# One unit in plain float32 instead of two, expert 0's weights split first, and x2 split in three parts

## The chip, the core and the metric

The kernel runs on one core of a Trainium2 chip. The core has TensorE (PE, matmuls; its weight loads have a row of their own, PEld), VectorE (DVE), ScalarE (ACT), GpSimd (POOL) and SyncE (SP, which issues DMAs). Each works through its own list of instructions in order; semaphores tie the lists together. The metric is the time of one execution in microseconds (us); lower is better.

## The reference

x holds 32 batches of 32 tokens of 128 features, cond 32 rows of 128. Two recurrent layers, a mixture of four experts with a shared one, and a modulated linear layer are each added to x.

```python
h = tanh(xW_t + h @ Wh)                    # per token t, from h0 = cond
x = x + rnn(x, cond, L0...)                # x1
x = x + rnn(x, cond, L1...)                # x2
gate = f(mean of x2 over tokens, cond)     # per batch and expert, two of four experts kept
y_e = gelu(x2 @ ew1[e] + eb1[e]) @ ew2[e] + eb2[e]
x = x2 + sum_e w[b, e] * mask_e * y_e + gelu(x2 @ sw1 + sb1) @ sw2 + sb2
x = x + (x * ys) @ weight * d
```

The hidden width of an expert is 512, four times 128. All of it is float32.

## The kernel before, in words

Everything is kept transposed: 128 features on the partitions, 1024 columns, 32 per token. A *quad* is four tokens, 128 columns.

The work of the experts is a list of twelve units, each an expert (or SHARED) and a range of tokens, UNITS. The first five are SHARED 0 to 4, expert 0 tokens 0 to 8, SHARED 4 to 16, expert 3 tokens 0 to 16, SHARED 16 to 32. A unit has four blocks, one for each 128 of the hidden 512, so unit 1 is blocks 4 to 7 and unit 4 begins with block 16. `up(k)` multiplies x2 by the block's part of the first weights into PSUM, `gelu(k)` on ACT makes `hid` of it, `down(k)` multiplies `hid` by the second weights and adds up over the four blocks.

A product is made in one of two ways. In *plain* blocks (the first PLAIN_UNITS units and the last one) one float32 matmul, which the trace shows as two passes. In all others both factors are split into a rounded part (`_hi`, fp32r) and the rest (`_lo`), and three matmuls are made: hi*hi, lo*hi, hi*lo. Each splitting is two VectorE instructions, a CAST for `_hi` and a subtraction (TENSOR_TENSOR) for `_lo`: of x2 (lines 447 and 449), of the weights (383 and 385 of the first, 390 and 392 of the second) and of `hid` (464 and 468).

All engines walk one loop of steps, s. Steps 0 to 31 do the first recurrence (PE line 677, tanh on ACT line 310), steps 6 to 37 the second (LAG = 6, lines 694 and 314). Block k's `up` stands in step 11 + 2k and its `down` in step 18 + 2k. On VectorE `x1_piece` makes x1 at the end of each quad of the first recurrence, `x2_quad` x2 of each quad of the second (steps 9, 13, ..., 37); behind quads 2, 4 and 7 a sum over tokens for the gate follows (line 453). SPLIT_STEP says in which step the weights of an expert are split, SPLIT_ORDER in which order. `gate_sums` (step 38, lines 516 to 519) makes the gate's input `agg`; PE's gate logits (line 815) stand in step 43, right behind `up(16)`, and wait for `agg`. The waits of `up` for x2 and weights stand at the first block of a unit, ahead of all three matmuls.

Of the kernel before, what the change touches and what calls it, by code (L numbers as in the profile page):

```python
# [5 lines left out]
B, T, D, H, E = 32, 32, 128, 512, 4  # L6
N = B * T
P = 128
NB = H // P
HEAD, WRIST = T // 3, 2 * (T // 3)  # L10
# [3 lines left out]
SHARED = E  # L14


LAG = 6
# [25 lines left out]
WEIGHT_ORDER = [SHARED, 0, 3, 1, 2]  # L43

X_CHUNKS = [(0, 1, 0, None), (1, 2, 1, 1), (2, 4, 2, 3), (4, 8, 0, 5)]
SPLIT_ORDER = [SHARED, 3, 1, 0, 2]
SPLIT_STEP = {SHARED: (12, 14), 3: (18, 20), 1: (24, 26), 0: (28, 30), 2: (32, 34)}


WARM_START, WARM_WAIT = 7, 2  # L50
WARM_STEP = [2] * 2 + [1] * 14
SMALL_END = FILL0 + 2 * AHEAD + 1
PSUM_FROM = 15
PLAIN_UNITS = 2
PLAIN = PLAIN_UNITS * NB


# [3 lines left out]
def build(nc, x, cond, wx0, wh0, b0, wx1, wh1, b1, gate_w, gate_b, time_w, time_b,  # L61
          ew1, eb1, ew2, eb2, sw1, sb1, sw2, sb2, w3, out):
    f32, f32r, i32, bf16 = mybir.dt.float32, mybir.dt.float32r, mybir.dt.int32, mybir.dt.bfloat16
    ALU, ACT, AX = mybir.AluOpType, mybir.ActivationFunctionType, mybir.AxisListType
    ctx = ExitStack()
    with ctx:
# [16 lines left out]
        x2T = sb("x2T", [P, N])  # L83
# [35 lines left out]
        sums = sb("sums", [P, 3, B])  # L119
# [36 lines left out]
        x1_ready, x2_sum, x2_top, x2_ready = sem("x1_ready"), sem("x2_sum"), sem("x2_top"), sem("x2_ready")  # L156
# [4 lines left out]
        gate_step, agg_ready, logit_ps = sem("gate_step"), sem("agg_ready"), sem("logit_ps")  # L161
# [196 lines left out]
        def _(dve):  # L358
# [52 lines left out]
            def mod_out():  # L411
                dve.wait_ge(mod_ps, 1)
                chained(nc.vector.tensor_tensor(mod[:], y_ps[1][0:B, 0:2 * E], timeb_sb[:], ALU.add))
                nc.vector.tensor_scalar(mod[:, 0:E], mod[:, 0:E], 1.0, None, ALU.add).then_inc(mod_ready, 1)
# [23 lines left out]
            def x2_quad(q):  # L438
                t0, t1 = q * G, q * G + G
                cols = slice(t0 * B, t1 * B)  # L440
                dve.wait_ge(tanh2_done, t1)
                dve.wait_ge(x1_ready, q + 1)
                nc.vector.tensor_tensor(x2T[:, cols].rearrange("p (t b) -> p t b", b=B),
                                        x1T[:, cols].rearrange("p (t b) -> p t b", b=B),
                                        h2[:, t0 + 1:t1 + 1, :], ALU.add).then_inc(x2_sum, 1)
                dve.wait_ge(x2_sum, q + 1)
                nc.vector.tensor_copy(x2_hi[:, cols], x2T[:, cols]).then_inc(x2_top, 1)
                dve.wait_ge(x2_top, q + 1)
                nc.vector.tensor_tensor(x2_lo[:, cols], x2T[:, cols], x2_hi[:, cols].bitcast(f32),
                                        ALU.subtract).then_inc(x2_ready, 1)  # L450
                for i, (a, b) in enumerate(((0, HEAD), (HEAD, WRIST), (WRIST, T))):
                    if t0 < b <= t1:
                        nc.vector.tensor_reduce(sums[:, i, :], x2T[:, a * B:b * B].rearrange("p (t b) -> p b t", b=B),
                                                AX.X, ALU.add).then_inc(gate_step, 1)

            def hidden_split(k):
                n = block(k)[3]
# [126 lines left out]
            for s in range(ALL_STEPS):  # L584
                if s < STEPS:
                    if x1_at(s) is not None:
                        x1_piece(x1_at(s))
                    if x2_at(s) is not None:
                        x2_quad(x2_at(s))
                for c, (_, _, _, at) in enumerate(X_CHUNKS):  # L590
                    if s == at:
                        tokens_out(c)
                if s == 6:
                    dve.wait_ge(list_ps, 1)
                    nc.vector.tensor_copy(bias_col[:], hid_ps[3][:, 64:64 + NROWS]).then_inc(bias_col_ready, 1)
                if s == 3:
                    demod_inputs()
                if s == 7:
                    demod_guess()
                if s in range(8, 8 + NEWTON):  # L600
                    demod_newton(s - 8)
                if s == 11:
                    gate_inputs()
                if s == 15:
                    mod_out()
                for e in SPLIT_ORDER:
                    if SPLIT_STEP[e][0] == s:
                        split_up(e)
                    if SPLIT_STEP[e][1] == s:
                        split_down(e)  # L610
                if slot(s)[0] is not None:
                    hidden_split(slot(s)[0])
                if unit_end(s) in shared_units:
                    shared_unit(unit_end(s))
                if unit_end(s) in late_units:
                    late_unit(unit_end(s))
                if s == GATE_STEP - 1:
                    gate_sums()
                if s == GATE_LOGITS + 1:
                    gate_logits()  # L620
                if s == GATE_LOGITS + 4:
                    gate_ranks()
                if s == GATE_LOGITS + 7:
                    gate_exp()
                if s == GATE_LOGITS + 10:
                    gate_weights()
                if s == GATE_SPREAD:
                    dve.wait_ge(wbc_ps, 1)
                    nc.vector.tensor_copy(w_bc[:].rearrange("p e b -> p (e b)"), rnn_ps[1][:, 0:E * B]).then_inc(w_ready, 1)  # L629
                for g, (_, _, _, before) in enumerate(GROUPS):  # L630
                    if s == (ALL_STEPS - before if g < len(GROUPS) - 1 else ALL_STEPS - 1):
                        last_layer(g)

        @blk.tensor
        def _(pe):
# [61 lines left out]
            def up(k):  # L697
                e, j, c0, n = block(k)
                if k % NB == 0:
                    quads = (UNITS[k // NB][2] + G - 1) // G  # L700
                    if plain(k):
                        pe.wait_ge(up_in[e], 16)
                        pe.wait_ge(x2_sum, quads)
                    else:
                        pe.wait_ge(up_ready, weight_rank[e] + 1)
                        pe.wait_ge(x2_ready, quads)
                if k >= HPS:
                    if k - HPS < PSUM_FROM:
                        pe.wait_ge(hid_act, k - HPS + 1)
                    else:  # L710
                        pe.wait_ge(hid_ready, k - HPS - PLAIN + 1)
                w = slice(j * P, (j + 1) * P)
                o = hid_ps[k % HPS][:, 0:n]
                if plain(k):
                    nc.tensor.matmul(o, up_raw[:, e, w], x2T[:, c0:c0 + n], start=True, stop=True).then_inc(hid_mm, 1)  # L715
                    return
                nc.tensor.matmul(o, up_hi[:, e, w], x2_hi[:, c0:c0 + n], start=True, stop=False)  # L717
                nc.tensor.matmul(o, up_hi[:, e, w], x2_lo[:, c0:c0 + n], start=False, stop=False)  # L718
                nc.tensor.matmul(o, up_lo[:, e, w], x2_hi[:, c0:c0 + n], start=False, stop=True).then_inc(hid_mm, 1)  # L719
# [129 lines left out]
```

## Time and profile before

| | us |
|---|---|
| three runs | 94.50 (median), 94.25, 94.94 |
| the profiled execution | 95.11 |
| its span, first to last instruction | 93.3 |
| outside the span | 1.8 |

Busy in that span: PE 86.2 us, PE weight loads 71.1, VectorE 64.2, ScalarE 59.4, GpSimd 17.0. The span is what the trace shows; a change of the span is a change of the time, as far as the 1.8 us outside it stay. A start in the timeline that is later than the end of the instruction before it on the same engine is idle time; gaps from about 0.15 us up are marked in brackets with the engine that ended them. Instructions of one engine overlap a little, so what one takes of its engine is the distance from its start to the next start.

### The profile page before, as it was taken

What the parts mean: (1) busy time and instruction counts of PE and PEld (TensorE: products, weight loads), DVE (VectorE), ACT (ScalarE), POOL (GpSimd) and SP (SyncE); (2) the same over time, 40 slices, a digit from 0 to 9 for tenths busy, and PEclk for the clock granted to TensorE, in tenths of its full rate; (3) what the DMA queues carried; (4) which work ended last, traced back from release to release, by engine and by line L of the source; (5) the groups of instructions that cost most, each with busy time, mean ns of one, the idle gap of its engine ahead of it and who ended that gap; (6) DMA issues with size and microseconds to landing.
All of it is one profiled execution on the core that took longest, in us unless ns stands there. A gap on an engine that the chain in (4) does not pass through costs nothing.

```text
span 93.3 us, 1583 instructions
## 1 busy us (share of the span) xinstructions
PE 86.2 (92%) x501; PEld 71.1 (76%) x501; DVE 64.2 (69%) x176; ACT 59.4 (64%) x146; POOL 17.0 (18%) x30
## 2 busy tenths in 40 slices
PE   5999999999999999999989999999999999999900
PEld 1265677888999998778778888788888889999700
DVE  0021648996986899999999589865565857569820
ACT  0504245777777667744758998899989989943000
POOL 4870000000000000000000000079550231970000
PEclk9999999999999999999999999999999999999997
DMA  0594999300000000000000000000000000000221
GB/s 11 163 196 144 247 323 341 91 0 0 0 4 4 0 7 0 0 0 0 0 0 0 0 0 7 0 0 0 4 0 0 0 0 0 0 11 4 80 85 56
DMA packets 6247, 4.14 MB, mean 44 GB/s; under 512 B 516, under 2 KB 5567, under 8 KB 6239
## 3 DMA queue, kind: packets, MB, share of 16 engines
q1 hardware_dynamic: 5862, 3.82, 14.5%
q0 software_dynamic: 192, 0.14, 0.6%
q10 hardware_dynamic: 184, 0.08, 0.3%
q8 instruction: 4, 0.07, 0.3%
q14 instruction: 5, 0.03, 0.1%
HBM read 3.52 MB, written 0.52 MB: 43 GB/s over the span
## 4 chain that ended last, share of the span: by engine, by line
PE 83%; DVE 4%; DMA 3%; ACT 3%; ACTq 1%; issue 1%; DVEq 0%
PE hid_ps L717 8%; PE rnn_ps L677 8%; PE y_ps L742 8%; PE y_ps L744 7%; PE y_ps L743 7%; PE hid_ps L718 7%; PE hid_ps L719 7%; PE rnn_ps L694 7%; PE y_ps L638 5%; PE hid_ps L715 5%; PE y_ps L738 4%; DMA cond_tok<-in_L_cond_b 3%; PE rnn_ps L671 3%; PE rnn_ps L688 3%; PE rnn_ps L755 1%; ACT hid L324 1%
## 5 line engine op out<-in xcount | busy, mean ns | idle before, releaser
L468 DVE TENSOR_TENSOR hid_lo<-hid_ps,hid_hi 128x512 fp32r<-128x512 f32 (+3 forms) x29 | 17.3, 605 | 9.3 <-ACT hid_hi L329 9.0
L324 ACT ACTIVATE hid_ps<-hid_ps,bias_col 128x512 f32<-128x512 f32 (+3 forms) x29 | 17.2, 595 | 3.3 <-PE hid_ps L719 2.1
L310 ACT ACTIVATE h<-rnn_ps,cond_col 128x32 f32<-128x32 f32 x32 | 9.2, 287 | 11.2 <-PE rnn_ps L677 11.1
L329 ACT ACTIVATE hid_hi<-hid_ps 128x512 fp32r<-128x512 f32 (+3 forms) x29 | 15.5, 534 | 0.9
L742 PE MATMUL y_ps<-hid_hi,dn_hi 128*128 128x512 f32 (+3 forms) x36 | 13.6, 378 | 0.0
L717 PE MATMUL hid_ps<-x_hi,up_hi 128*128 128x512 f32 (+3 forms) x36 | 13.5, 375 | 0.0
L324 ACT ACTIVATE hid<-hid_ps,bias_col 128x128 f32<-128x128 f32 (+4 forms) x19 | 9.5, 498 | 6.2 <-PE hid_ps L715 3.1
L718 PE MATMUL hid_ps<-x_lo,up_hi 128*128 128x512 f32 (+3 forms) x36 | 12.9, 360 | 0.0
L743 PE MATMUL y_ps<-hid_hi,dn_lo 128*128 128x512 f32 (+3 forms) x36 | 12.9, 359 | 0.0
L719 PE MATMUL hid_ps<-x_hi,up_lo 128*128 128x512 f32 (+3 forms) x36 | 12.9, 359 | 0.0
L744 PE MATMUL y_ps<-hid_lo,dn_hi 128*128 128x512 f32 (+3 forms) x36 | 12.9, 358 | 0.0
L677 PEld LDWEIGHTS rnn_ps<-h,wh_sb 128*128 128x128 f32 x64 | 10.2, 194 | 3.5 <-ACT h L310 2.7
L694 PE MATMUL rnn_ps<-h,wh_sb 128*128 128x32 f32 x64 | 11.7, 265 | 0.4 <-ACT h L314 0.4
L638 PE MATMUL y_ps<-warm_src 128*128 128x512 bf16 x27 | 10.8, 466 | 1.1 <-DVE warm_src L359 1.1
L677 PE MATMUL rnn_ps<-h,wh_sb 128*128 128x32 f32 x64 | 11.3, 259 | 0.5 <-ACT h L310 0.5
L694 PEld LDWEIGHTS rnn_ps<-h,wh_sb 128*128 128x128 f32 x64 | 9.7, 190 | 1.6 <-ACT h L314 1.2
L314 ACT ACTIVATE h<-rnn_ps,cond_col 128x32 f32<-128x32 f32 x32 | 9.2, 288 | 1.8 <-PE rnn_ps L694 1.5
L275 POOL TENSOR_TENSOR w_ys<-w_bc,ysT 128x32 f32<-128x32 f32 x1 | 0.3, 253 | 54.7 <-DVE w_bc L629 54.7
L270 POOL TENSOR_TENSOR mix<-mix,wy 128x512 f32<-128x512 f32 (+2 forms) x5 | 5.8, 1151 | 10.5 <-DVE wy L500 7.0
L717 PEld LDWEIGHTS hid_ps<-x_hi,up_hi 128*128 128x128 f32 x36 | 6.8, 188 | 1.0
L742 PEld LDWEIGHTS y_ps<-hid_hi,dn_hi 128*128 128x128 f32 x36 | 6.8, 188 | 0.9
L718 PEld LDWEIGHTS hid_ps<-x_lo,up_hi 128*128 128x128 f32 x36 | 6.8, 188 | 0.9
(132 smaller groups left out, 137.8 us busy)
## 6 DMA issues: line engine op xcount, KB each, us to landing
up_raw<-in_L_cond_ew SPq DMA_DIRECT2D x4, 256.0 KB, 6.1
dn_raw<-in_L_cond_ew SPq DMA_DIRECT2D x4, 256.0 KB, 5.9
out<-o_sb SPq DMA_DIRECT2D x7, 64.0 KB
x_tok<-in_x SPq DMA_DIRECT2D x4, 96.0 KB, 2.9
up_raw<-in_L_cond_sw SPq DMA_DIRECT2D x1, 256.0 KB, 2.8
dn_raw<-in_L_cond_sw SPq DMA_DIRECT2D x1, 256.0 KB, 3.2
x_tok<-in_x SPq DMA_DIRECT2D x2, 64.0 KB
wh_sb<-in_L_cond_Wh SPq DMA_DIRECT2D x2, 64.0 KB, 2.9
```

Of the source, the lines that this page charges most:

```text
L324: nc.scalar.activation(gelu_out(k, n), hid_ps[k % HPS][:, 0:n], ACT.Gelu_apprx_tanh, bias=bias_col[:, e * NB + j:e * NB + j + 1]).then_inc ...
L329: nc.scalar.activation(hid_hi[:, k % HB, 0:n], gelu_out(k, n), ACT.Identity).then_inc(hid_top_act, 1)
L468: nc.vector.tensor_tensor(hid_lo[:, k % HB, 0:n], gelu_out(k, n), hid_hi[:, k % HB, 0:n].bitcast(f32), ALU.subtract).then_inc(hid_ready, 1)
L638: nc.tensor.matmul(into[:].rearrange("p (r c) -> p r c", c=P), warm_src[:], warm_src[:].rearrange("p (r c) -> p r c", r=1).broadcast_to([P ...
L677: nc.tensor.matmul(rnn_view(0)[:, t % G, :], wh0_sb[:], h1[:, t, :], start=False, stop=True, skip_group_check=True).then_inc(pre1_ready, 1)
L694: nc.tensor.matmul(rnn_view(1)[:, t % G, :], wh1_sb[:], h2[:, t, :], start=False, stop=True, skip_group_check=True).then_inc(pre2_ready, 1)
L717: nc.tensor.matmul(o, up_hi[:, e, w], x2_hi[:, c0:c0 + n], start=True, stop=False)
L718: nc.tensor.matmul(o, up_hi[:, e, w], x2_lo[:, c0:c0 + n], start=False, stop=False)
L719: nc.tensor.matmul(o, up_lo[:, e, w], x2_hi[:, c0:c0 + n], start=False, stop=True).then_inc(hid_mm, 1)
L742: nc.tensor.matmul(o, dn_hi[:, e, j, :], h_hi, start=j == 0, stop=False)
L743: nc.tensor.matmul(o, dn_lo[:, e, j, :], h_hi, start=False, stop=False)
L744: last = nc.tensor.matmul(o, dn_hi[:, e, j, :], h_lo, start=False, stop=j == NB - 1)
```

## The change

PLAIN_UNITS goes from 2 to 1: unit 1, blocks 4 to 7 with 256 columns, is made from split values. So expert 0's weights, which were split fourth, are split first, and SHARED, 3, 1 and 2 follow some steps later than before. The splitting of x2 is taken out of `x2_quad`: quads 0 and 1 are rounded in step 16 and their rest is made in step 17, quads 2 and 3 in steps 22 and 23, quads 4 to 7 in steps 38 and 39. The wait of `up` on `x2_ready` counts parts instead of quads.

```diff
-SPLIT_ORDER = [SHARED, 3, 1, 0, 2]
-SPLIT_STEP = {SHARED: (12, 14), 3: (18, 20), 1: (24, 26), 0: (28, 30), 2: (32, 34)}
+SPLIT_ORDER = [0, SHARED, 3, 1, 2]
+SPLIT_STEP = {0: (12, 15), SHARED: (19, 21), 3: (25, 27), 1: (29, 31), 2: (33, 35)}
+X2_PARTS = [(0, 2, LAG + 10), (2, 4, LAG + 16), (4, 8, LAG + 32)]
...
-PLAIN_UNITS = 2
+PLAIN_UNITS = 1
...
-                dve.wait_ge(x2_sum, q + 1)
+                for i, (a, b) in enumerate(((0, HEAD), (HEAD, WRIST), (WRIST, T))):
+                    if t0 < b <= t1:
+                        dve.wait_ge(x2_sum, q + 1)
+                        nc.vector.tensor_reduce(sums[:, i, :], x2T[:, a * B:b * B].rearrange("p (t b) -> p b t", b=B),
+                                                AX.X, ALU.add).then_inc(gate_step, 1)
+
+            def x2_round(h):
+                q0, q1, _ = X2_PARTS[h]
+                cols = slice(q0 * P, q1 * P)
+                dve.wait_ge(x2_sum, q1)
                 nc.vector.tensor_copy(x2_hi[:, cols], x2T[:, cols]).then_inc(x2_top, 1)
-                dve.wait_ge(x2_top, q + 1)
+
+            def x2_rest(h):
+                q0, q1, _ = X2_PARTS[h]
+                cols = slice(q0 * P, q1 * P)
+                dve.wait_ge(x2_top, h + 1)
                 nc.vector.tensor_tensor(x2_lo[:, cols], x2T[:, cols], x2_hi[:, cols].bitcast(f32),
                                         ALU.subtract).then_inc(x2_ready, 1)
...
+                for h, (_, _, at) in enumerate(X2_PARTS):
+                    if s == at:
+                        x2_round(h)
+                    if s == at + 1:
+                        x2_rest(h)
...
-                        pe.wait_ge(x2_ready, quads)
+                        pe.wait_ge(x2_ready, 1 + sum(1 for _, q1, _ in X2_PARTS if q1 < quads))
```

VectorE's list around the gate sums, before, from quad 7 of x2 (step 37) on; `x_hi` and `x_lo` are the parts of x2, and what stands in brackets is what an instruction waits for:

```order
L443 TENSOR_TENSOR x2T<-x1T,h 128x128 [waits x1_ready,tanh2_done]
L447 CAST x_hi<-x2T 128x128 [waits x2_sum]
L449 TENSOR_TENSOR x_lo<-x2T,x_hi 128x128 [waits x2_top]
L453 TENSOR_REDUCE sums<-x2T 128x32
L464 CAST hid_hi<-hid 128x512 [waits down_done,hid_act]
L468 TENSOR_TENSOR hid_lo<-hid,hid_hi 128x512 [waits hid_top]
L516 TENSOR_TENSOR agg<-sums 128x32 [waits gate_step]
L517 TENSOR_TENSOR agg<-sums 128x32
L519 TENSOR_TENSOR agg<-agg,sums 128x32 [waits agg_ready]
```

The same place in the changed kernel:

```order
L446 TENSOR_TENSOR x2T<-x1T,h 128x128 [waits x1_ready,tanh2_done]
L452 TENSOR_REDUCE sums<-x2T 128x32 [waits x2_sum]
L476 CAST hid_hi<-hid 128x512 [waits down_done,hid_act]
L480 TENSOR_TENSOR hid_lo<-hid,hid_hi 128x512 [waits hid_top]
L459 CAST x_hi<-x2T 128x512 [waits x2_sum]
L528 TENSOR_TENSOR agg<-sums 128x32 [waits gate_step]
L529 TENSOR_TENSOR agg<-sums 128x32
L531 TENSOR_TENSOR agg<-agg,sums 128x32 [waits agg_ready]
L465 TENSOR_TENSOR x_lo<-x2T,x_hi 128x512 [waits x2_top]
```

The last `x_lo`, which stood fourth from the splitting of quad 7, has moved behind block 13's split and the three gate sums.

PE's list at the place that waits for it, in the changed kernel: block 16's `up` (step 43) and the gate logits behind it. In the kernel before it reads the same, with its own line numbers.

```order
L734 MATMUL hid_ps0<-x2_hi,up_hi 128x512 [waits hid_act,x2_ready,up_ready]
L735 MATMUL hid_ps0<-x2_lo,up_hi 128x512
L736 MATMUL hid_ps0<-x2_hi,up_lo 128x512
L832 MATMUL rnn_ps0<-gatew_sb,agg 32x4 [waits agg_ready]
L832 MATMUL rnn_ps0<-gatew_sb,agg 32x4 x2
L759 MATMUL y_ps1<-hid_hi,dn_hi 128x512 [waits hid_ready]
```

On PE nothing moved here; what `x2_ready` stands for has.

VectorE's list from quad 4 of x2 (step 25) to the x1 of quad 6 (step 27), before:

```order
L443 TENSOR_TENSOR x2T<-x1T,h 128x128
L447 CAST x_hi<-x2T 128x128
L449 TENSOR_TENSOR x_lo<-x2T,x_hi 128x128
L453 TENSOR_REDUCE sums<-x2T 128x32
L390 CAST dn_hi<-dn_raw 128x512
L392 TENSOR_TENSOR dn_lo<-dn_raw,dn_hi 128x512
L434 TENSOR_TENSOR x1T<-xT,h 128x128
```

And changed:

```order
L446 TENSOR_TENSOR x2T<-x1T,h 128x128
L452 TENSOR_REDUCE sums<-x2T 128x32
L386 CAST up_hi<-up_raw 128x512
L388 TENSOR_TENSOR up_lo<-up_raw,up_hi 128x512
L476 CAST hid_hi<-hid 128x256
L480 TENSOR_TENSOR hid_lo<-hid,hid_hi 128x256
L437 TENSOR_TENSOR x1T<-xT,h 128x128
```

The pair for x2 is gone, a split of block 7's `hid` (128x256) has come, and the split of weights is that of expert 3's first weights, where expert 1's second ones stood.

## Rows read from the trace of the kernel before

**Rows 1.** Stretches of the span: busy time and count by engine, granted clock.

```profile
core 0: us, PE busy (x) PEld busy (x) DVE busy (x) ACT busy (x) POOL busy (x), PEclk, DMA share, GB/s
30.50:46.60 16.10, 15.74 (x95) 13.35 (x93) 15.31 (x39) 10.48 (x29) 0.00 (x0) 1.00 0.01 1
48.00:60.00 12.00, 12.00 (x61) 10.04 (x60) 10.00 (x36) 10.22 (x21) 0.00 (x0) 1.00 0.01 1
```

**Rows 2.** Timeline of PE around the gate logits: start, length, instruction.

```profile
45.92 0.39 PE L717 MATMUL hid_ps<-x_hi,up_hi 128*128 128x512 f32 x1
...
47.04 0.35 PE L815 MATMUL rnn_ps<-gatew_sb,agg 128*32 128x4 f32 x6 [0.27 <-DVE agg L519]
47.33 0.50 PE L742 MATMUL y_ps<-hid_hi,dn_hi 128*128 128x512 f32 x1
...
48.12 0.39 PE L717 MATMUL hid_ps<-x_hi,up_hi 128*128 128x512 f32 x1
```

**Rows 3.** Timeline of PE, a plain and a split `up` with what follows.

```profile
24.32 0.68 PE L715 MATMUL hid_ps<-x2T,up_raw 128*128 128x256 f32 x2
24.84 0.38 PE L671 MATMUL rnn_ps<-xT,wx_sb 128*128 128x128 f32 x2
...
31.98 0.42 PE L717 MATMUL hid_ps<-x_hi,up_hi 128*128 128x384 f32 x1
...
32.58 0.38 PE L671 MATMUL rnn_ps<-xT,wx_sb 128*128 128x128 f32 x2
```

**Rows 4.** Timeline of VectorE, from quad 3 of x2 to the gate sums.

```profile
26.78 0.28 DVE L443 TENSOR_TENSOR x2T<-x1T,h 128x128 f32<-128x128 f32 x1
...
29.71 0.35 DVE L475 SCALAR_TENSOR_TENSOR mix<-y_ps,bias_col,x2T 128x128 f32<-128x128 f32 x1
30.52 0.29 DVE L443 TENSOR_TENSOR x2T<-x1T,h 128x128 f32<-128x128 f32 x1 [0.45 <-ACT h L314]
...
32.99 0.28 DVE L434 TENSOR_TENSOR x1T<-xT,h 128x128 f32<-128x128 f32 x1
33.39 0.36 DVE L464 CAST hid_hi<-hid 128x384 fp32r<-128x384 f32 x1
...
35.33 0.28 DVE L443 TENSOR_TENSOR x2T<-x1T,h 128x128 f32<-128x128 f32 x1
35.65 0.23 DVE L447 CAST x_hi<-x2T 128x128 fp32r<-128x128 f32 x1
...
36.12 0.35 DVE L464 CAST hid_hi<-hid 128x384 fp32r<-128x384 f32 x1
...
36.98 0.42 DVE L390 CAST dn_hi<-dn_raw 128x512 fp32r<-128x512 f32 x1
...
38.05 0.28 DVE L434 TENSOR_TENSOR x1T<-xT,h 128x128 f32<-128x128 f32 x1
38.25 0.35 DVE L464 CAST hid_hi<-hid 128x384 fp32r<-128x384 f32 x1
...
46.58 0.18 DVE L516 TENSOR_TENSOR agg<-sums 128x32 f32<-128x32 f32 x1
...
46.80 0.19 DVE L519 TENSOR_TENSOR agg<-agg,sums 128x32 f32<-128x32 f32 x1
46.91 0.42 DVE L464 CAST hid_hi<-hid 128x512 fp32r<-128x512 f32 x1
```

**Rows 5.** A group by line and shape: busy us, mean ns of one, idle before.

```profile
L468 DVE TENSOR_TENSOR hid_lo<-hid_ps,hid_hi 128x256 fp32r<-128x256 f32 x4 | 1.7, 425 | 1.0 <-ACT hid_hi L329 1.0
```

**Rows 6.** The experts' first weights: ns min/median/max, first and last start; landing.

```profile
L383 DVE CAST up_hi<-up_raw x5: 416/420/423, 18.9 to 39.1; 128x512 fp32r<-128x512 f32 x5
L385 DVE TENSOR_TENSOR up_lo<-up_raw,up_hi x5: 691/693/694, 19.4 to 39.6; 128x512 fp32r<-128x512 f32 x5
L231 SPq DMA_DIRECT2D up_raw<-in_L_cond_ew x4: 499/506/1887, 7.9 to 11.0; - x4
...
DMA to landing us min/median/max: 2.8/5.8/6.9
```

**Rows 7.** A stretch behind PE's last matmul, columns as in rows 1.

```profile
89.00:92.00 3.00, 0.00 (x0) 0.00 (x0) 0.41 (x2) 0.00 (x0) 0.00 (x0) 1.00 0.28 84
```

More of the change, by code:

```diff
@@ L445, in x2_quad @@
                                         h2[:, t0 + 1:t1 + 1, :], ALU.add).then_inc(x2_sum, 1)
-                dve.wait_ge(x2_sum, q + 1)
+                for i, (a, b) in enumerate(((0, HEAD), (HEAD, WRIST), (WRIST, T))):
[7 more added lines that the diff above has]
+                dve.wait_ge(x2_sum, q1)
                 nc.vector.tensor_copy(x2_hi[:, cols], x2T[:, cols]).then_inc(x2_top, 1)
-                dve.wait_ge(x2_top, q + 1)
+            def x2_rest(h):
+                q0, q1, _ = X2_PARTS[h]
+                cols = slice(q0 * P, q1 * P)
+                dve.wait_ge(x2_top, h + 1)
                 nc.vector.tensor_tensor(x2_lo[:, cols], x2T[:, cols], x2_hi[:, cols].bitcast(f32),
                                         ALU.subtract).then_inc(x2_ready, 1)
[L451 to L454, printed above, removed]
             def hidden_split(k):
```

## The prediction

> **What bounds the kernel now.** I read the busy time by stretch first, then the timelines of PE and VectorE around the place where PE waits. Behind 48 us PE is busy without a break [rows 1], so a delay or a gain that PE has there reaches the end whole. Ahead of it, from the recurrences to the gate, VectorE is the fuller engine in the sense that matters: 15.31 us of instructions in 16.10 us [rows 1], and its timeline from 30.52 us on runs on without a marked gap up to the gate sums [rows 4]. The one place where the two meet is the gate: PE ends block 16's `up`, which began at 45.92, and then stands until VectorE's `agg`, 46.80 + 0.19 = 46.99; the logits begin at 47.04 and the next `down` at 47.33 [rows 2, 4]. So the time of before is set by PE up to some 30 us, by VectorE's list from there to 47 us, and by PE again to the end. A change ahead of 47 us is worth what it does to that meeting.
>
> **What PE saves.** Unit 1's eight products of 256 columns change form. A plain one takes 24.84 - 24.32 = 0.52 us of PE between its neighbours; a split one of 384 columns takes 32.58 - 31.98 = 0.60 [rows 3], one of 512 takes 48.12 - 47.33 = 0.79 [rows 2], that is 0.19 for 128 columns, so one of 256 takes about 0.42. Eight times 0.10 is 0.8 us, of which one `down` is beside a wait for ACT's tanh and will not show; some 0.6 us are left by step 43, and PE would come to `up(16)` at 45.92 - 0.6 = 45.3. What becomes of this depends on VectorE.
>
> **What VectorE gets and loses.** Prices, as distance to the next start, from its timeline [rows 4]: a pair (CAST and subtraction) of 128 columns 36.12 - 35.65 = 0.47; of 384 columns 36.98 - 36.12 = 0.86; of 512 columns 38.05 - 36.98 = 1.07; an x1 piece or x2 sum 38.25 - 38.05 = 0.20, but 35.65 - 35.33 = 0.32 where the next instruction waits for its result. No pair of 256 stands in the trace. The three that do are 0.20 apart for each 128 columns, so I take 0.67; its subtraction alone is in the rows with 425 ns, from `hid` in PSUM [rows 5]. Its bounds are the neighbours, 0.47 and 0.86, and it can't be below or above these without breaking a line that three sizes keep.
>
> Over the whole kernel VectorE gets four pairs of 256 for `hid` (+2.7) and loses eight pairs of 128 for x2, for which it gets two of 256 and one of 512 (-3.8 + 2.4): about one us more in all. More weighs what stands where. The old list split 128 columns of x2 at a time as they came. The new one leaves the 512 columns of quads 4 to 7 to the end: rounded in step 38, the rest made in step 39, behind the gate sums. And `up(16)` in step 43, the first block on tokens 16 to 32, waits for that third part. In front of it stand also more weights than before, since SHARED, 3, 1 and 2 come later.
>
> **When the third part is done.** I replay VectorE's list from two points that PE and ACT fix. The x2 sum of quad 3 (26.78) hangs on a tanh of ACT. Up to there the new list is shorter (three splits of weights instead of four, one pair of `hid`, no three small pairs of x2 but one of 256), so VectorE will be there in time and start at about 26.8. From there to the sum of quad 4: the sum 0.20, SHARED's second weights 1.07, block 5's pair 0.67, quads 2 and 3 of x2 0.67, x1 0.20, block 6's pair 0.67, the `mix` of unit 0 at most its 0.35: 3.83 us, 30.6 at most. Before, this sum began at 30.52 and waited 0.45 us for its tanh [rows 4]; that wait is filled now, and the start stays where it was. I take 30.5.
>
> From that start to the gate sums VectorE took 46.58 - 30.52 = 16.06 us before. Changed: four pairs of x2 go, 4 x 0.47 = -1.88; two of the four sums are no longer waited for at once, 2 x 0.12 = -0.24; the hole in front of block 8's pair (33.39 instead of 32.99 + 0.20) closes, -0.20, as VectorE now comes later than ACT there; six halves of weights are split instead of five, +1.07; block 7's pair of 256, +0.67; the CAST of 512 columns of x2, +0.42 [rows 6]; and the gate sums themselves, 46.91 - 46.58 = +0.33, which now stand ahead of what PE wants. That is 16.23 us. So the subtraction of the third part starts at 30.5 + 16.23 = 46.73, takes 0.69 [rows 6] and ends at 47.42. The gate sums before it end at 46.7, 0.3 us earlier than before, but that no longer counts.
>
> **The sum.** PE can begin `up(16)` at 47.42 + 0.05 (the distance from 46.99 to 47.04 at the old wait), 47.47 instead of 45.92: it stands some 2.1 us. With its first weight load not hidden `up(16)` takes 0.79, as the `down` behind the logits did; the logits follow without a wait of their own and take 47.33 - 47.04 = 0.29. The next `down` starts at 48.55 instead of 47.33, **1.22 us later**. Behind it nothing gives any of it back: PE has no gap for the next 12 us [rows 1], and block 14's `hid`, split next on VectorE (47.34 + 1.07 = 48.4), is there well before its `down`, some 50 us. All of PE's saving of 0.6 us goes into the wait. On the profiled execution that is 95.11 + 1.22 = 96.3, on the median of the runs, which lies 0.6 below it, 94.5 + 1.22 = **95.7**.
>
> Edits at no cost: expert 0's weights, split first, are issued at 7.9 and land at the latest 6.9 us on, 14.8, while the first split of weights is at 18.9 [rows 6]; the cover is 4 us. Unit 1 needs quads 0 and 1 by step 19, and their rest, in step 17 behind a gate sum, comes about when PE wants it; PE may stand 0.1 or 0.2 us there, which the later wait swallows like any loss of PE ahead of 45.3 + 2.1. The x1 piece of quad 7, late on VectorE behind the new pairs, is near 37.6 and wanted near 38; if it is late, the same wait swallows that too.
>
> The bounds: four pairs of 256 stand in the chain from 26.8 on (blocks 5, 6, 7 and the second part of x2). At 0.47 each the end comes 0.8 earlier, +0.4 us; at 0.86 it comes 0.8 later, +2.0. The middle is what three sizes in a line say, so I keep +0.7 to +1.7 as the forecast's own range, 95.2 to 96.2.
>
> **Rivals.** *VectorE has time to spare after all* (not slower): if the third part is ready when PE comes, the saving shows and the wait for `agg` is gone. That needs the subtraction done by 45.3, two us earlier than my replay; then the `down` behind the logits starts at 45.3 + 0.70 + 0.29 = 46.3 instead of 47.33, 93.5. It decides from 46.2 on: with the third part done by then, 1.2 us before my time, nothing is lost. For it speaks that VectorE's busy time is 0.8 us below the stretch [rows 1], overlaps apart; against it that of this stretch I could find a single hole of 0.20.
>
> *The pairs of 256 are cheap*: as 128 columns each, +0.4 us, 94.9. For it speaks only that the size isn't in the trace; against it the line of three sizes.
>
> *PE's clock falls in the wait.* PE would do the work behind the wait at 1.2 GHz instead of 2.4 for some time, and each us of its matmuls would take two: two us of them at that level make 95.7 + 2 = 97.7. The trace speaks against it: in the three us from 89 to 92, in which PE did nothing, the granted clock was 1.00 [rows 7], 2.4 GHz, and the wait is shorter. The Trainium skill (TensorE: Matmul & The Clock Gate, Part 1) says that the engine's clock is throttled by default and that activity holds it up, so a long wait between matmuls can cost more than itself; by that the change would be worse than the wait alone.
>
> **How the numbers follow.** The forecast has 0.75, the cheap pairs 0.12, time to spare 0.07, the clock 0.06. About 1% of 94.5, 0.95 us, is what can be told from no change here. Of the forecast's own range about a fifth lies below +0.95; with the clock that makes slower 0.66. Same takes that fifth, the cheap pairs and most of the second rival: 0.30. Faster, 0.04, needs VectorE even earlier than that. The range of 8 in 10 leaves out the clock and the bottom of the second rival and adds the runs' own spread of 0.3: 95.0 to 96.6.
>
> **What would show it.** Right: the 128x512 subtraction of x2 on VectorE starts near 46.7 and ends near 47.4; the idle time of PE ahead of block 16's `up` is some two us and is put down to it; the logits behind have no idle time; PE is busy without a break from there, all of it 1.2 us later than before; VectorE has no gap from 27 to 48. A pair of 256 near 0.67, a split `up` of 256 near 0.42. Wrong: a gap on VectorE in that stretch, which would mean that my list waits for ACT somewhere; a granted clock below 1.00 after 47 us; or a PE that comes to `up(16)` later than 47 for another reason.

## The result and the profile after

In five runs of each on one chip the changed kernel took 96.14 us (median; 95.44 to 96.19), the kernel before 94.84 (94.25 to 95.0): ratio 1.0151, 95% interval 1.0109 to 1.0192. The change costs 1.3 us. The profiled execution took 96.19 us (before 95.11), its span 94.4 (93.3). Ratios and their intervals here and below leave out executions that took over 1.5% more than the fastest of the same kernel, while the medians and the lists of single runs include them; the profiled executions of e8 and e9 are such ones.

The two profiled executions don't start alike: the first product with x1T, the input of the second recurrence, starts at 11.62 in the kernel before and at 11.30 in the changed one, because one of the first loads landed earlier. Where times of the two are compared below, 0.32 us are added to those of the changed kernel, and this is said.

The stretches that answer to [rows 1] (busy time and count by engine, granted clock), and two around the gate:

```profile
core 0: us, PE busy (x) PEld busy (x) DVE busy (x) ACT busy (x) POOL busy (x), PEclk, DMA share, GB/s
30.20:46.30 16.10, 14.97 (x96) 13.04 (x94) 15.58 (x38) 10.53 (x29) 0.00 (x0) 1.00 0.00 1
48.00:60.00 12.00, 12.00 (x65) 10.19 (x64) 9.79 (x36) 10.67 (x21) 0.00 (x0) 1.00 0.01 1
45.20:47.20 2.00, 0.47 (x3) 0.10 (x1) 2.00 (x7) 1.01 (x2) 0.00 (x0) 1.00 0.00 0
47.20:50.00 2.80, 2.80 (x16) 2.07 (x17) 2.46 (x5) 1.28 (x3) 0.00 (x0) 1.00 0.00 0
```

Ahead of the gate PE's busy time fell from 15.74 to 14.97 us and VectorE's rose from 15.31 to 15.58. In the two us from 45.20 PE has 0.47 us of work and VectorE 2.00: one engine stands and the other doesn't. The granted clock is 1.00 (2.4 GHz) in all four. Behind 48 us PE is as full as before.

PE around the gate logits, which answers to [rows 2] (start, length, line, instruction, idle time before it):

```profile
45.21 0.40 PE L761 MATMUL y_ps<-hid_lo,dn_hi 128*128 128x512 f32 x1
47.13 0.47 PE L734 MATMUL hid_ps<-x_hi,up_hi 128*128 128x512 f32 x1 [1.53 <-issue]
...
47.99 0.35 PE L832 MATMUL rnn_ps<-gatew_sb,agg 128*32 128x4 f32 x6
48.28 0.50 PE L759 MATMUL y_ps<-hid_hi,dn_hi 128*128 128x512 f32 x1
```

The wait has moved from the logits (0.27 us behind `agg` before) to block 16's `up`, the first instruction of the row at 47.13. From start to start it is 47.13 - 45.21 = 1.92 us where such a matmul takes 0.23, so PE stands some 1.7 us. The logits behind it have no idle time, and the next `down` starts at 48.28; with the 0.32 that is 48.60 against 47.33.

VectorE, which answers to [rows 4] (same columns): a pair of 256 columns, the x2 sum of quad 4, and the last us ahead of the gate.

```profile
27.78 0.29 DVE L476 CAST hid_hi<-hid 128x256 fp32r<-128x256 f32 x1
...
28.44 0.29 DVE L459 CAST x_hi<-x2T 128x256 fp32r<-128x256 f32 x1
...
30.17 0.29 DVE L446 TENSOR_TENSOR x2T<-x1T,h 128x128 f32<-128x128 f32 x1
...
45.68 0.42 DVE L459 CAST x_hi<-x2T 128x512 fp32r<-128x512 f32 x1
46.02 0.18 DVE L528 TENSOR_TENSOR agg<-sums 128x32 f32<-128x32 f32 x1
...
46.24 0.19 DVE L531 TENSOR_TENSOR agg<-agg,sums 128x32 f32<-128x32 f32 x1
46.34 0.68 DVE L465 TENSOR_TENSOR x_lo<-x2T,x_hi 128x512 fp32r<-128x512 f32 x1
```

The third part's subtraction ends at 46.34 + 0.68 = 47.02, and PE's `up` begins 0.11 later. From 26.50 to beyond 49 this timeline has no row with an idle time.

PE's split products of 256 columns and what follows them, which answers to [rows 3]:

```profile
24.18 0.35 PE L734 MATMUL hid_ps<-x_hi,up_hi 128*128 128x256 f32 x1
...
24.61 0.38 PE L688 MATMUL rnn_ps<-xT,wx_sb 128*128 128x128 f32 x2
...
33.12 0.40 PE L694 MATMUL rnn_ps<-h,wh_sb 128*128 128x32 f32 x2
33.36 0.39 PE L711 MATMUL rnn_ps<-h,wh_sb 128*128 128x32 f32 x2
```

A split one takes 24.61 - 24.18 = 0.43 us (0.44 for the three after it) where a plain one took 0.52.

**Where all kernels of this study stand.** Two stretches don't depend on the start: from the first product with x1T to the first matmul of the `down` behind the logits, and from there to the last VectorE instruction (the output's add). Each number is the difference of two starts in the timelines of one profiled execution.

| kernel | x1T product | `down` behind the logits | last add | first stretch | second stretch | ratio of times (95%) |
|---|---|---|---|---|---|---|
| before | 11.62 | 47.33 | 88.92 | 35.71 | 41.59 | |
| changed | 11.30 | 48.28 | 89.84 | 36.98 | 41.56 | 1.0151 (1.0109 to 1.0192) |
| x2 in parts only | 10.54 | 46.44 | 88.00 | 35.90 | 41.56 | 1.0009 (0.9973 to 1.0045) |
| unit and order only | 11.29 | 48.32 | 89.91 | 37.03 | 41.59 | 1.0122 (1.0075 to 1.0169) |
| changed, rest earlier | 10.79 | 47.44 | 88.98 | 36.65 | 41.54 | 1.0071 (1.0037 to 1.0105) |
| changed, two CASTs more | 10.53 | 48.19 | 91.30 | 37.66 | 43.11 | 1.0232 (1.0172 to 1.0292) |
| the same, PE kept at work | 12.78 | 50.44 | 92.00 | 37.66 | 41.56 | 1.0204 (1.0159 to 1.0249) |
| changed, split late | 10.75 | 46.37 | 88.23 | 35.62 | 41.86 | 1.0017 (0.9988 to 1.0046) |
| before, split late | 11.42 | 46.77 | 88.63 | 35.35 | 41.86 | 1.0010 (0.9982 to 1.0037) |
| changed, split late, rest earlier | 10.86 | 46.19 | 88.05 | 35.33 | 41.86 | 0.9997 (0.9959 to 1.0034) |
| changed, split late in gaps, rest earlier | 11.32 | 46.66 | 88.22 | 35.34 | 41.56 | 0.9940 (0.9909 to 0.9971) |
| before, split late in gaps | 11.30 | 46.65 | 88.22 | 35.35 | 41.57 | 0.9964 (0.9930 to 0.9997) |

The change adds 36.98 - 35.71 = 1.27 us to the first stretch and nothing to the second.

### The profile page after: what moved, and what is told of

It is laid out like the page before. It is cut to its first block, busy times and chain, and to the rows that moved or that the text cites. A ratio compares the mean times of both kernels' runs of the same rounds, so it can differ in the third digit from the quotient of the medians.

```text
span 94.4 us, 1601 instructions
## 1 busy us (share of the span) xinstructions
PE 86.0 (91%) x509; PEld 71.5 (76%) x509; DVE 65.1 (69%) x174; ACT 59.5 (63%) x146; POOL 17.0 (18%) x30
## 4 chain that ended last, share of the span: by engine, by line
PE 88%; ACT 3%; issue 2%; DVE 1%; DVEq 0%
PE hid_ps L734 10%; PE y_ps L759 8%; PE y_ps L655 8%; PE hid_ps L735 8%; PE hid_ps L736 8%; PE y_ps L761 8%; PE y_ps L760 8%; PE rnn_ps L694 8%; PE rnn_ps L711 7%; PE rnn_ps L688 3%; PE y_ps L755 3%; PE rnn_ps L705 3%; PE hid_ps L732 2%; PE rnn_ps L772 1%; ACT hid L327 1%
## 5 line engine op out<-in xcount | busy, mean ns | idle before, releaser
L734 PE MATMUL hid_ps<-x_hi,up_hi 128*128 128x512 f32 (+3 forms) x40 | 15.1, 376 | 1.6 <-issue 1.5
L759 PE MATMUL y_ps<-hid_hi,dn_hi 128*128 128x512 f32 (+3 forms) x40 | 15.0, 375 | 0.0
L735 PE MATMUL hid_ps<-x_lo,up_hi 128*128 128x512 f32 (+3 forms) x40 | 14.1, 352 | 0.0
L736 PE MATMUL hid_ps<-x_hi,up_lo 128*128 128x512 f32 (+3 forms) x40 | 14.1, 352 | 0.0
L760 PE MATMUL y_ps<-hid_hi,dn_lo 128*128 128x512 f32 (+3 forms) x40 | 14.0, 351 | 0.0
L761 PE MATMUL y_ps<-hid_lo,dn_hi 128*128 128x512 f32 (+3 forms) x40 | 14.0, 351 | 0.0
L734 PEld LDWEIGHTS hid_ps<-x_hi,up_hi 128*128 128x128 f32 x40 | 7.5, 189 | 3.0 <-issue 1.9
L759 PEld LDWEIGHTS y_ps<-hid_hi,dn_hi 128*128 128x128 f32 x40 | 7.5, 189 | 0.9
L736 PEld LDWEIGHTS hid_ps<-x_hi,up_lo 128*128 128x128 f32 x40 | 7.5, 188 | 0.9
L761 PEld LDWEIGHTS y_ps<-hid_lo,dn_hi 128*128 128x128 f32 x40 | 7.5, 188 | 0.9
```

Source lines behind the costliest of these rows:

```text
L759: nc.tensor.matmul(o, dn_hi[:, e, j, :], h_hi, start=j == 0, stop=False)
L760: nc.tensor.matmul(o, dn_lo[:, e, j, :], h_hi, start=False, stop=False)
L761: last = nc.tensor.matmul(o, dn_hi[:, e, j, :], h_lo, start=False, stop=j == NB - 1)
```

## The experiments

The theory: VectorE's list up to the gate has grown and PE waits there for its end, the third part of x2; what is taken from or added to that list ahead of the hand-over shows one for one. The rivals: the three parts of x2 alone do it, by their late end; or PE's new form of unit 1 and the weights' order do something of their own.

### e1_parts_only: the parts without the unit

Both units plain and the old order of the weights; only x2's three parts stay.

```diff
-SPLIT_ORDER = [0, SHARED, 3, 1, 2]
-SPLIT_STEP = {0: (12, 15), SHARED: (19, 21), 3: (25, 27), 1: (29, 31), 2: (33, 35)}
+SPLIT_ORDER = [SHARED, 3, 1, 0, 2]
+SPLIT_STEP = {SHARED: (12, 14), 3: (18, 20), 1: (24, 26), 0: (28, 30), 2: (32, 34)}
-PLAIN_UNITS = 1
+PLAIN_UNITS = 2
```

Expected:

> The kernel before with x2 split in three parts as in the changed kernel, but unit 1 plain and the weights split in the old order and steps. My theory is that the loss comes from VectorE's whole list ahead of block 16's up (more pairs and more weights in front, then the late third part), so without the new pairs and with expert 0's weights where they were the third part is ready only some 0.4 us after PE comes: up(16) begins near 46.4 instead of 45.92, the logits no longer wait, and the time is 0.0 to +0.4 us against the kernel before. Rival, the parts alone: the third part behind the gate sums costs the same whatever stands in front, and the time is +1.2 us or more.

Measured: 94.90 us in twelve runs, ratio 1.0009 (0.9973 to 1.0045). PE around block 16's `up`:

```profile
45.29 0.47 PE L734 MATMUL hid_ps<-x_hi,up_hi 128*128 128x512 f32 x1 [0.32 <-issue]
```

PE waits at the same place, but 0.32 us and not 1.53: the first stretch is 0.19 longer than before, too little to tell in the runs. The late third part alone doesn't cost the 1.3 us; the time is in the range that I expected, 0.0 to +0.4.

### e2_unit_only: the unit and the order without the parts

The kernel before, with x2 split quad by quad as it was.

```diff
-SPLIT_ORDER = [SHARED, 3, 1, 0, 2]
-SPLIT_STEP = {SHARED: (12, 14), 3: (18, 20), 1: (24, 26), 0: (28, 30), 2: (32, 34)}
+SPLIT_ORDER = [0, SHARED, 3, 1, 2]
+SPLIT_STEP = {0: (12, 15), SHARED: (19, 21), 3: (25, 27), 1: (29, 31), 2: (33, 35)}
-PLAIN_UNITS = 2
+PLAIN_UNITS = 1
```

Expected:

> Unit 1 split and expert 0's weights first as in the changed kernel, but x2 split quad by quad as before. My theory: VectorE's list up to the gate sums gets three half splits, pairs and small pairs more, agg comes near 48.5 instead of 46.99, PE stands at the gate logits instead of at up(16), and the time is +1.2 to +1.8 us against the kernel before, as slow as the changed kernel or slower. Rival, the parts alone: without the parts the loss is gone, and PE's cheaper unit 1 shows as -0.2 to -0.6 us.

Measured: 96.00 us, ratio 1.0122 (1.0075 to 1.0169). PE, and VectorE's last gate sum:

```profile
45.95 0.44 PE L717 MATMUL hid_ps<-x_hi,up_hi 128*128 128x512 f32 x1
...
48.04 0.35 PE L815 MATMUL rnn_ps<-gatew_sb,agg 128*32 128x4 f32 x6 [1.18 <-DVE agg L519]
```

```profile
47.79 0.19 DVE L519 TENSOR_TENSOR agg<-agg,sums 128x32 f32<-128x32 f32 x1
```

Here `up(16)` doesn't wait, since its x2 is ready quad by quad, and the same delay stands at the logits: 1.18 us for `agg`, whose last sum ends at 47.98. The first stretch is 1.32 longer. So the unit and the order lengthen VectorE's list by 1.3 us up to the gate. The parts of x2 shorten it: counted from the start of the kernel before, the last gate sum ends at 47.98 + 0.33 = 48.31 here and at 46.75 in the changed kernel. But they hand their last part over behind it, and the two nearly cancel. Which instruction of PE meets the end of the list is of no account. How much of the 1.3 us is the split unit's and how much the new order's was not measured apart: a split unit 1 needs expert 0's weights early, and no run has the order alone.

### e3_rest_first: the rest a step earlier

```diff
-X2_PARTS = [(0, 2, LAG + 10), (2, 4, LAG + 16), (4, 8, LAG + 32)]
+X2_PARTS = [(0, 2, LAG + 10), (2, 4, LAG + 16), (4, 8, LAG + 31)]
```

The third part's rounding moves ahead of block 13's `hid` and its rest ahead of the gate sums.

Expected:

> The changed kernel with the third part one step earlier: rounded in step 37 and its rest made in step 38 ahead of the gate sums (0.33 us on VectorE) instead of behind them. My theory: PE leaves the wait at up(16) 0.33 us earlier, agg is still there before the logits want it, and the time is 0.2 to 0.4 us below the changed kernel, +0.9 to +1.2 against the kernel before. A rival by which PE's form of unit 1 or a lower clock makes the loss expects no difference to the changed kernel.

Measured: 95.31 us in twelve runs, ratio 1.0071 (1.0037 to 1.0105), against 1.0151 of the change. PE, and the rest on VectorE:

```profile
44.71 0.40 PE L761 MATMUL y_ps<-hid_lo,dn_hi 128*128 128x512 f32 x1
46.30 0.47 PE L734 MATMUL hid_ps<-x_hi,up_hi 128*128 128x512 f32 x1 [1.19 <-issue]
```

```profile
45.51 0.68 DVE L465 TENSOR_TENSOR x_lo<-x2T,x_hi 128x512 fp32r<-128x512 f32 x1
46.11 0.18 DVE L528 TENSOR_TENSOR agg<-sums 128x32 f32<-128x32 f32 x1
```

From start to start PE takes 46.30 - 44.71 = 1.59 us there, 0.33 less than the 1.92 of the changed kernel: the gate sums, now behind the rest, took 46.34 - 46.02 = 0.32 ahead of it. The runs gain more, 0.8%, but the intervals reach down to what the trace shows; in the table the stretch gains 0.33.

### e4_two_casts: more work in VectorE's list

```diff
+        filler = sb("filler", [P, 2, H], f32r)
...
+                if s == 36:
+                    for i in range(2):
+                        nc.vector.tensor_copy(filler[:, i, :], up_raw[:, 2, :])
```

Two CASTs of 512 columns that nothing needs, in step 36.

Expected:

> The changed kernel with two more instructions on VectorE in step 36, CASTs of 128x512 into a tile that nobody reads (0.34 us each from start to start). My theory: VectorE's list is what PE waits for, so up(16) begins 0.7 us later and the time is 0.6 to 0.8 us above the changed kernel, one for one. If PE's own work or the clock made the loss, VectorE would have room for them and nothing would change.

Measured: 97.29 us, ratio 1.0232 (1.0172 to 1.0292); single runs from 96.46 to 100.29. The six fall in two by the mean clock that was granted over the whole execution: 96.46 to 96.88 us at 0.996 or 0.997, 97.69 to 100.29 at 0.951 to 0.969; the profiled one, 97.69, is of the second kind. The filler on VectorE, PE at the gate and behind it, and the clock there:

```profile
42.76 0.75 DVE L626 CAST filler<-up_raw 128x512 fp32r<-128x512 f32 x2
43.43 0.28 DVE L447 TENSOR_TENSOR x2T<-x1T,h 128x128 f32<-128x128 f32 x1
```

```profile
44.44 0.40 PE L765 MATMUL y_ps<-hid_lo,dn_hi 128*128 128x512 f32 x1
47.05 0.47 PE L738 MATMUL hid_ps<-x_hi,up_hi 128*128 128x512 f32 x1 [2.21 <-issue]
...
49.05 0.63 PE L738 MATMUL hid_ps<-x_hi,up_hi 128*128 128x512 f32 x1
49.48 0.63 PE L739 MATMUL hid_ps<-x_lo,up_hi 128*128 128x512 f32 x1
```

```profile
44.60:47.00 2.40, 0.23 (x1) 0.00 (x0) 2.37 (x9) 0.84 (x2) 0.00 (x0) 1.00 0.00 0
...
49.00:50.00 1.00, 1.00 (x4) 0.76 (x3) 0.69 (x2) 0.31 (x1) 0.00 (x0) 0.50 0.00 0
50.00:52.00 2.00, 2.00 (x6) 1.58 (x5) 0.85 (x6) 1.35 (x3) 0.00 (x0) 0.50 0.00 0
52.00:53.00 1.00, 1.00 (x5) 0.83 (x4) 0.69 (x1) 0.16 (x1) 0.00 (x0) 0.84 0.00 0
```

The two CASTs take 43.43 - 42.76 = 0.67 us, and from start to start PE takes 47.05 - 44.44 = 2.61 at `up(16)`, 0.69 more than the changed kernel: one for one. That settles that VectorE's list up to the third part sets the time of `up(16)`.

More came with it. The granted clock was 1.00 up to 48.5 and 0.50, which is 1.2 GHz, from 49.00 on, some 1.9 us after PE had started again, and it stayed there for over three us; a matmul of 512 columns takes 49.48 - 49.05 = 0.43 there and not 0.23. In the table the second stretch is 43.11 - 41.56 = 1.55 us longer than in the changed kernel. During the wait itself the level was 1.00: the row of an idle stretch does not tell what comes behind it.

### e8_two_casts_warm: the same wait with PE at work

The kernel of e4 with eight matmuls on an unused bank ahead of `up(16)`.

```diff
+                if up_block == 16:
+                    pe.wait_ge(tanh2_done, T)
+                    keep_warm(8, rnn_ps[1])
```

Expected:

> The kernel with two more CASTs on VectorE (the wait at up(16) 0.7 us longer), and eight matmuls of 128x512 on constant data in front of up(16), 0.22 us each, into a PSUM bank that is free there. In the run without them PE's clock was at half from 48.9 to 52.2 us, behind the longest wait of all these kernels, which took some 1.6 us more in that execution. If the idle PE brought the clock down, it stays at 1.00 here and the time is that of the longer wait alone, the changed kernel's + 0.7 (96.6 to 96.9). If the clock falls for another reason (the added instructions, the chip), the time stays spread from 96.5 to 100.

Measured: 97.17 us, ratio 1.0204 (1.0159 to 1.0249); single runs from 96.04 to 98.29. PE and the clock:

```profile
46.97 1.90 PE L659 MATMUL rnn_ps<-warm_src 128*128 128x512 bf16 x8
49.30 0.47 PE L738 MATMUL hid_ps<-x_hi,up_hi 128*128 128x512 f32 x1 [0.43 <-issue]
```

```profile
50.20:52.00 1.80, 1.80 (x14) 1.51 (x14) 1.49 (x4) 1.26 (x2) 0.00 (x0) 1.00 0.00 0
```

The first stretch is that of e4 to the hundredth, 37.66, and the second is back at 41.56, with the clock at 1.00 throughout. The kernels differ only by work for PE in the wait, but the two series ran on two chips. The mean clock of all six runs is 0.985 or more, where three of e4's six are at 0.951 to 0.969, so none shows such a fall. The times say less: the median is above the 96.6 to 96.9 that I expected, the two intervals overlap, and this profiled execution, the longest of its six, lost 2.25 us ahead of the first x1T product (12.78 against 10.53), where the eight matmuls have no part.

### e5, e6, e7: expert 2's split taken off the list

Expert 2's weights are needed from block 32 on. Their split goes from steps 33 and 35 to steps 65 and 69, in the changed kernel (e5), in the kernel before (e6), and in the changed kernel with the rest of e3 (e7).

```diff
-SPLIT_STEP = {0: (12, 15), SHARED: (19, 21), 3: (25, 27), 1: (29, 31), 2: (33, 35)}
+SPLIT_STEP = {0: (12, 15), SHARED: (19, 21), 3: (25, 27), 1: (29, 31), 2: (65, 69)}
```

Expected of e5:

> The changed kernel with expert 2's weights split in steps 65 and 69 instead of 33 and 35: 2.1 us of VectorE go from in front of the gate to where it has room; expert 2's first unit comes later still. My theory, that VectorE's list up to the third part of x2 is what PE waits for: VectorE then waits for ACT's gelu here and there, the third part comes some 1.5 us earlier, PE stands 0.2 to 0.4 us at up(16), and the time is 0.1 to 0.5 us below the kernel before, 1.5 us or more below the changed kernel. A rival by which the order of the other weights or the split unit makes the loss expects the time of the changed kernel.

Expected of e6:

> The kernel before with the same one step: expert 2's weights split in steps 65 and 69 instead of 32 and 34. My theory: agg is there before PE wants it, the wait of 0.27 us and the load behind it go, and the time is 0.3 to 0.5 us below the kernel before. It gives what the change is worth once VectorE no longer binds: against this kernel the changed one with late split and rest first should be better by what PE saves in unit 1 up to the gate, 0.16 us by the trace of the changed kernel.

Expected of e7:

> The changed kernel with expert 2's weights split in steps 65 and 69 and the third part of x2 one step earlier, ahead of the gate sums. My theory: neither the third part nor agg is waited for, PE runs through up(16) and the logits, and the time is 0.4 to 0.7 us below the kernel before: the fastest of these. A rival by which the split unit itself costs as much as it saves expects no more than the kernel before with the late split, -0.3 to -0.5.

Measured: ratios 1.0017 (0.9988 to 1.0046), 1.0010 (0.9982 to 1.0037) and 0.9997 (0.9959 to 1.0034). In e5 the whole loss is gone, as the theory has it: 2 x 1.07 us less in the list, and the first stretch falls from 36.98 to 35.62. But the gain over the kernel before that I expected, 0.1 to 0.7 us in the three, isn't there, and e7 is not better than e6 by the 0.16 us that I expected of the split unit. The first stretches of e6 and e7 have the gain, 35.35 and 35.33 against 35.71; the second stretch of all three is 0.3 longer. PE of e7 at a `down` of that stretch, its waits (us in total, times, longest), and what VectorE and GpSimd do ahead of it:

```profile
64.10 0.40 PE L736 MATMUL hid_ps<-x_hi,up_lo 128*128 128x512 f32 x1
64.49 0.50 PE L759 MATMUL y_ps<-hid_hi,dn_hi 128*128 128x512 f32 x1
64.83 0.39 PE L760 MATMUL y_ps<-hid_hi,dn_lo 128*128 128x512 f32 x1
```

```profile
PEld y_ps L759 <- DVE hid_lo L480: 0.6, 2, 0.4
```

```profile
62.17 1.66 DVE L388 TENSOR_TENSOR up_lo<-up_raw,up_hi 128x512 fp32r<-128x512 f32 x1
```

```profile
61.78 1.51 POOL L284 TENSOR_TENSOR y_sb<-y_sb,w_bc 128x512 f32<-128x512 f32 x1
```

PE goes from 64.10 to 64.49 and from 64.49 to 64.83 where its step is 0.23: 0.16 and 0.11, together 0.27. The split at step 65 stands behind a `wy` of VectorE and in front of the `hid_lo` that this `down` needs, and its subtraction takes 1.66 us where the others of its kind take 0.69 [rows 6]. It begins while GpSimd is in an instruction that lasts until 61.78 + 1.51 = 63.29, and ends 0.54 behind that. The subtraction of step 69 begins inside a GpSimd instruction too and takes 1.25 us; e5 and e6 show the same two lengths, and no weight subtraction ahead of the gate in these traces is longer than 0.69. So the time was given back in a second meeting of PE and VectorE, ahead of which VectorE had lost 1.66 - 0.69 = 0.97 us, by these rows to GpSimd. No run changed GpSimd's work alone.

### e9, e10: the late split where VectorE has room

Of e7's timeline two places of VectorE with an idle time were taken, ahead of steps 63 and 77; e9 is the changed kernel with the rest of e3, e10 the kernel before.

```diff
-... 2: (65, 69)}
+... 2: (63, 77)}
```

Expected of e9:

> The changed kernel with the rest of the third part first, and expert 2's two splits in steps 63 and 77, each beside an idle time of VectorE (0.81 and 0.73 us in the trace of the version with steps 65 and 69), where VectorE gives 1.07 us of work some 1.5 us of room. From the first x1T product of the second recurrence to the down behind the logits PE should take 35.3 us as in that version, and from there to the last instruction 41.6 as in the kernel before, not 41.9: PE's waits for hid_lo are gone. That is 0.4 us below the kernel before, about 94.2, ratio 0.996. If the 0.3 us that were given back come from something else than these waits, the second stretch stays at 41.9 and the ratio at 1.000.

Expected of e10:

> The kernel before with nothing changed but expert 2's two splits, moved to steps 63 and 77. The same theory: 35.35 us from the first x1T product to the down behind the logits (35.71 before), 41.6 from there to the end, 0.35 us below the kernel before, ratio 0.996. If the waits for hid_lo are not what gave 0.3 us back, 41.9 and 1.000.

Measured: 94.26 us, ratio 0.9940 (0.9909 to 0.9971), and 94.33 us, ratio 0.9964 (0.9930 to 0.9997), against 94.72 of the kernel before in the same series. In both the row of waits for `hid_lo` is gone, and both stretches are as expected: 35.34 and 35.35, then 41.56 and 41.57. PE of e9 at the gate, and its first late split on VectorE:

```profile
45.26 0.40 PE L761 MATMUL y_ps<-hid_lo,dn_hi 128*128 128x512 f32 x1
45.51 0.47 PE L734 MATMUL hid_ps<-x_hi,up_hi 128*128 128x512 f32 x1
...
46.38 0.35 PE L832 MATMUL rnn_ps<-gatew_sb,agg 128*32 128x4 f32 x6
```

```profile
60.22 0.42 DVE L386 CAST up_hi<-up_raw 128x512 fp32r<-128x512 f32 x1
60.67 0.69 DVE L388 TENSOR_TENSOR up_lo<-up_raw,up_hi 128x512 fp32r<-128x512 f32 x1
```

PE waits neither at `up(16)` nor at the logits. The subtraction takes 0.69 us here. It begins 0.05 us ahead of a GpSimd instruction (60.72), and now that one is longer, 1.25 us where the same one takes 0.73 in e7; the second split, at 69.81, meets no GpSimd work. So "room" is room on VectorE and no GpSimd instruction under way; the two were not tried apart.

Both are better than the kernel before, and the change itself has no part in it: the stretches of e9 and e10 are the same, and their intervals overlap. `up(16)` of e10:

```profile
45.58 0.39 PE L717 MATMUL hid_ps<-x_hi,up_hi 128*128 128x512 f32 x1
```

From the x1T product to `up(16)` e9 takes 45.51 - 11.32 = 34.19 us and e10 45.58 - 11.30 = 34.28. The 0.09 that the split unit saves there go at once: from `up(16)` to the `down` behind the logits e9 takes 1.15 us and e10 1.07, as the third part, done at 44.72 + 0.69 = 45.41 in e9, comes too late for the first weight load to be hidden.

## Why the prediction was right, and where one step missed

**What bounds it.** VectorE's list sets PE at the gate: shown by e4 (0.67 us added, 0.69 later), by e3 (0.32 taken from ahead of the rest, 0.33 earlier) and by e5.

**The pairs of 256.** Predicted 0.67 between 0.47 and 0.86; the rows give 28.44 - 27.78 = 0.66. The line of three sizes held, and the rival of cheap pairs falls.

**The replay.** The x2 sum of quad 4 was put at 30.5 and is at 30.17 + 0.32 = 30.49. The list from there to the third part's subtraction was put at 16.23 us and takes 46.34 - 30.17 = 16.17. The subtraction was to start at 46.73 and starts at 46.66, to take 0.69 and takes 0.68. The gate sums were to end at 46.7 and end at 46.24 + 0.19 + 0.32 = 46.75.

**The meeting.** `up(16)` was put at 47.47 and starts at 47.45; the hand-over takes 0.11 us, not 0.05. From `up(16)` to the logits are 47.99 - 47.13 = 0.86 us, not 0.79, then 0.29 as predicted. The next `down` is 1.27 us later than before, predicted 1.22, and nothing is given back: the second stretch is 41.56 against 41.59. The median of 96.14 us lies 0.44 above the 95.7 of the forecast, but 0.34 of that is the kernel before, at 94.84 in these runs and not at 94.5.

**The step that failed** is what PE saves, "some 0.6 us left by step 43". A product of 256 saves 0.52 - 0.43 = 0.09 and not 0.10, but that isn't it. PE was to come to `up(16)` at 45.3; it would have come at 45.21 + 0.23 + 0.32 = 45.76 against 45.92, so 0.16 us are left. Two things that keep the saving from showing were too small in the sum. The first is the wait at the first block of unit 1, which I had named and not taken off: VectorE's `x_lo` of quads 0 and 1 ends at 24.08, and the `up` begins 24.18 + 0.32 - 24.32 = 0.18 us later than before. The four `up`s make that good and gain 0.10 more (in the timelines the matmul behind the last one starts at 30.09 and, before, at 30.51), and the first `down` adds 0.07. The second is the tanh. I had put one `down` of four beside a wait for it; three are. ACT's tanh and the weight load of the small matmul behind the second `down`, and this matmul and the next in the kernel before:

```profile
32.78 0.28 ACT L313 ACTIVATE h<-rnn_ps,cond_col 128x32 f32<-128x32 f32 x1
```

```profile
33.11 0.30 PEld L694 LDWEIGHTS rnn_ps<-h,wh_sb 128*128 128x128 f32 x2
```

```profile
33.68 0.32 PE L677 MATMUL rnn_ps<-h,wh_sb 128*128 128x32 f32 x2
33.84 0.39 PE L694 MATMUL rnn_ps<-h,wh_sb 128*128 128x32 f32 x2
```

The split `down` brings PE to this matmul 33.68 - 33.12 - 0.32 = 0.24 us earlier than before. But its load needs `h` and begins at 33.11, just behind the tanh's end at 33.06; the matmul takes 33.36 - 33.12 = 0.24 us to the next instead of 0.16, and the lead is back at 0.16. The third `down` goes the same way, the fourth stands beside the marked wait.

So the idle time was some 1.7 us, not 2.1. It made no difference to the time, because the wait swallows what PE has over, as the prediction said; that the forecast did not suffer from this step is owed to the wait and not to the sum. Had VectorE been in time, the rival of 93.5 would have been 0.66 us off: it puts the `down` behind the logits 1.03 us earlier, and in e9, where VectorE is in time, the first stretch is 35.71 - 35.34 = 0.37 shorter than before, no more than e10 has without the change.

**What was to show it.** The idle time stands where it should, but the profile puts it down to "issue", not to VectorE: in the timeline, and in the waits as "PE hid_ps L734 <- issue: 1.5, 1, 1.5". That VectorE is behind it is shown by e3 and e4, not by that name.

**The rivals.** VectorE has no time to spare: no idle row from 26.50 on. The clock stayed at 1.00 in the profiled execution of the change, and no 2.1 us were lost to it. But my ground against that rival, [rows 7], was weak: nothing ran on PE behind that stretch, in the us after it, 92 to 93, the same trace reads 0.52, and e4 shows a level of 1.00 in the wait and 0.50 some time behind it. The rival was nearer than I thought: in e4, whose wait is 0.69 us longer, it came. The Trainium skill (TensorE: Matmul & The Clock Gate, Part 1) says that activity is what releases the throttle of the clock; e4 and e8 agree, with 43.11 against 41.56 us in the second stretch, and the changed kernel shows a wait of some 1.7 us that passed without a fall.

## What to carry to other kernels

Where one engine works without a gap and another meets it at one point, replay the first one's list up to that point: what an edit saves on the other engine is worth nothing, and an edit that lightens one unit can cost more than it gives by the instructions that it puts in front of the meeting. What isn't needed until later is to be moved behind the meeting, but to a place where the trace shows room, on the engines beside it too: in steps 65 and 69, beside GpSimd's work, it gave nothing, in 63 and 77 0.4 to 0.6%. And a wait whose end the profile calls "issue" has a cause; lengthen what you suspect and see if the wait follows.

## What the runs showed of the hardware

- **In e4 the clock fell behind the wait, not in it.** PE stood from about 44.67 to 47.05, worked at 1.00 for some 1.9 us, and then ran at 0.50 for over three; with matmuls in the same wait (e8, another chip) it did not fall. The wait of 1.7 us of the change didn't bring it in the profiled execution, which is the longest of the five. The mean clock of the five is 0.986 to 0.999, so none shows a fall like e4's (0.951 to 0.969); a short one can't be excluded, since the profiled execution of e5 has 0.980 with a fall only behind PE's last matmul.
- **Subtractions of VectorE were longer beside GpSimd.** One of 512 columns of weights took 1.66 and 1.25 us when it began inside a GpSimd instruction (e5, e6 and e7) and 0.69 ahead of the gate, where GpSimd has none; when it began 0.05 us ahead of one (e9), GpSimd's took 1.25 instead of 0.73. A `hid_lo`, which reads `hid` from PSUM, took 0.69 inside a GpSimd instruction (e9, 63.63).
- **The start varies between executions.** Two matmuls of the start that keep PE at work, in e4 and in e8:

```profile
4.61 0.60 PE L659 MATMUL y_ps<-warm_src 128*128 128x512 bf16 x2
```

```profile
5.15 1.03 PE L659 MATMUL y_ps<-warm_src 128*128 128x512 bf16 x2
```

The same pair takes 0.60 or 1.03 us. The x1T product came between 10.53 and 12.78 us, which is more than the change moves; why the pair is slower in some executions stays open. Its 1.03 us are near what two matmuls of 512 columns take in e4 at 0.50 (0.43 from start to start, 0.63 long), though the granted clock reads 1.00 there in both traces; that the level was lower at the start is not shown.
